# A perceiver layer on one core: transposed context for 1024 rows, and two pairs of transposes in a row

**Profile.** How to read it: one execution, slowest core, us unless ns; L and a number is a source line. 1 busy time by engine, 2 the same in 40 slices (tenths; PEclk the granted TensorE clock), 3 DMA queues, 4 the chain that set the end, 5 groups by cost and what they waited for, 6 DMA issues and landing times.

```text
span 1507.8 us, 17635 instructions
## 1 busy us (share of the span) xinstructions
PE 1443.6 (96%) x7218; PEld 698.9 (46%) x7218; DVE 715.5 (47%) x1219; ACT 382.8 (25%) x605; POOL 2.4 (0%) x10
## 2 busy tenths in 40 slices
PE   5899999999999969999999999999999999999994
PEld 2644445445454434444555555444444444444442
DVE  1323324234242278865767775745787751003006
ACT  0212213112031122113444443112666653000003
POOL 0000000000000000000000000000000000000000
PEclk9899999999999989999999999999999999999997
DMA  9999988989859476664334433222566641111112
GB/s 378 399 391 379 388 308 339 384 315 371 328 231 379 191 280 227 222 242 153 125 120 140 133 119 112 61 79 56 161 184 186 190 117 53 39 39 39 39 32 111
DMA packets 103374, 303.05 MB, mean 201 GB/s; under 512 B 39928, under 2 KB 48504, under 8 KB 90488
## 3 DMA queue, kind: packets, MB, share of 16 engines
q1 hardware_dynamic: 101280, 294.60, 54.5%
q10 hardware_dynamic: 2016, 7.34, 1.2%
HBM read 277.27 MB, written 24.64 MB: 200 GB/s over the span
## 4 chain that ended last, share of the span: by engine, by line
PE 79%; issue 16%; DVE 2%; DMA 2%; ACT 1%; SPq 0%; DVEq 0%; POOLq 0%; POOL 0%; ACTq 0%
PE ps L798 15%; PE ps L921 14%; PE ps L742 12%; PE ps L784 7%; PE ps L874 7%; PE ps L655 6%; PE ps L696 6%; PE ps L673 4%; PE ps L676 2%; DMA ctx_sb<-in_ctx 2%; PE ps L724 2%; PE ps L820 1%; PE ps L838 1%; PE ps L775 1%; PE ps L638 0%
## 5 line engine op out<-in xcount | busy, mean ns | idle before, releaser
L798 PE MATMUL ps<-x2T,wqk_sb 128*128 128x512 f32 x512 | 224.1, 594 | 0.0
L934 PE MATMUL ps<-t_half,h_hi 128*128 128x512 f16 x512 | 194.0, 379 | 0.0
L934 PE MATMUL ps<-t_half,h_lo 128*128 128x512 f16 x512 | 194.0, 379 | 0.0
L742 PE MATMUL ps<-ctx_sb,attnT 128*64 128x512 f32 (+1 forms) x832 | 180.3, 593 | 0.0
L486 ACT ACTIVATE stg<-ps 128x512 f32<-128x512 f32 (+1 forms) x96 | 54.0, 562 | 392.5 <-PE ps L676 320.5
L798 PEld LDWEIGHTS ps<-x2T,wqk_sb 128*128 128x128 f32 x512 | 95.6, 190 | 112.9 <-issue 112.4
L1014 DVE COPY stg<-ps 128x512 f32<-128x512 f32 (+1 forms) x96 | 62.1, 647 | 146.2 <-PE ps L676 88.4
L921 PE MATMUL ps<-x3h,t_buf 128*128 128x512 f16 x512 | 120.9, 379 | 0.0
L921 PE MATMUL ps<-x3l,t_buf 128*128 128x512 f16 x512 | 120.9, 379 | 0.0
L874 PE MATMUL ps<-wo_sb,oT 128*128 128x512 f32 x256 | 113.2, 599 | 0.3 <-ACT oT L558 0.3
L742 PEld LDWEIGHTS ps<-ctx_sb,attnT 128*64 128x64 f32 (+1 forms) x832 | 58.9, 137 | 115.4 <-issue 108.6
(11 more groups left out here) (162 smaller groups left out, 1423.9 us busy)
## 6 DMA issues: line engine op xcount, KB each, us to landing
ctxT<-in_ctxT SPq DMA_DIRECT2D x64, 896.0 KB, 19.2
ctx_sb<-in_ctx SPq DMA_DIRECT2D x16, 2048.0 KB, 10.0
ctx_sb<-in_ctx SPq DMA_DIRECT2D x8, 4096.0 KB, 17.3
ctx_sb<-in_ctx SPq DMA_DIRECT2D x8, 3072.0 KB, 19.7
w_scan<-in_w1t SPq DMA_DIRECT2D x32, 512.0 KB, 4.9
w_buf<-in_w1t SPq DMA_DIRECT2D x32, 512.0 KB, 3.6
w_scan<-in_w2t SPq DMA_DIRECT2D x32, 512.0 KB, 4.6
t_dram<-t_out SPq DMA_DIRECT2D x64, 256.0 KB, 2.0
```

The costliest lines, as they stand in the source:

```text
L742: ins = mm(bank(ea + hf)[C * b:C * b + C, :], attnT[0:w, slots[mt], C * b:C * b + C], ctx_sb[0:w, mt, b, hf * BANK:hf * BANK + BANK], star ...
L798: ins = mm(bank(b0 + hf), wqk_sb[:, w, c, :], x2T[:, c, hf * BANK:hf * BANK + BANK], start=(c == 0), stop=(c == NC - 1))
L934: ins = mm(bank(t), part[:, t * P:t * P + P], t_half[:, hc % 8, :], start=(hc == 0 and n == 0), stop=(hc == HC - 1 and n == 1))
```

**Old kernel.**

| quantity | before |
| --- | --- |
| median of 3 runs | 1510.58 us |
| profiled execution, its own time | 1509.63 us |
| span in the trace | 1507.8 us |
| TensorE busy | 1443.6 us (96%) |
| VectorE busy | 715.5 us (47%) |
| ScalarE busy | 382.8 us (25%) |
| matmuls, lines 655, 673, 676, 696, 742: share of the chain that ended last | 6%, 4%, 2%, 6%, 12% |
| load of one ctxT chunk, issue to landing | 896 KB, median 19.2 us |

**Task.**

```python
# x: (16, 64, 1024), ctx: (16, 1601, 1024)
x1 = layernorm(x)
energy = einsum('bcn,bmn->bcm', x1, ctx)
attn = softmax(energy, axis=-1)
attn = attn / (1e-9 + attn.sum(axis=1, keepdims=True))
x_r = einsum('bcm,bmn->bcn', attn, ctx)
t = x1 - (einsum('oc,bcn->bon', conv_w, x_r) + conv_b[None, :, None])
x = x + x1 + relu(batchnorm(t))      # mean and variance over b and n
x = x + differential_attention(layernorm(x), Wq, Wk, Wv, Wo, ...)   # 8 heads, 64 x 64 causal
x = x + quantize(ternary_linear(gelu(ternary_linear(layernorm(x), W1)), W2))
```

**Change tried.** TM goes from 7 to 8, so 1024 rows of transposed context come from memory, and a chunk of ctxT grows from 896 to 1024 columns of two batches; its slots go from 8 to 6. Row block 7 is no longer transposed on TensorE: 10 pairs are left of 12. The pairs go two at a time: the transposes of two pairs, then the energies of two earlier ones, with stg four deep and a second pair of PSUM banks for every other pair. In the first tile the loads of context blocks and of ctxT chunks alternate, and so do chunk_energies and the pairs. In later tiles the loads are put in another order too, the first transposes wait for both other groups of blocks at once, and VectorE takes the statistics of the next tile ahead of its copies.

```diff
-TM = 7
+TM = 8
 TW = TM * P
 AW = P + 2
-SLOTS = 8
-
-N_GROUPS = ((7, 8), (9, 10), (11, 12), (0, 1, 2, 3), (4, 5, 6))
+SLOTS = 6
+
+N_GROUPS = ((8, 9), (10,), (11, 12), (0, 1, 2, 3), (4, 5, 6, 7))
 PV_GROUPS = N_GROUPS
 LAST_GROUPS = ((0, 1, 2, 3), (6, 7, 8), (9, 10), (4, 5), (11, 12))
 G = len(N_GROUPS)
-UNITS = ((7, 8, 9), (10, 11, 0), (12,), (1, 2, 3), (4, 5, 6))
+UNITS = ((8, 9, 10), (11, 0, 1), (12,), (2, 3, 4), (5, 6, 7))
 LAST_UNITS = ((0, 1, 2), (3, 6, 7), (8, 9, 10), (4, 5, 11), (12,))
 U = len(UNITS)
 SINGLES = [(mt, half) for mt in range(TM, MT) for half in range(2)]
-PAIRS = SINGLES[:2] + [("wide", c) for c in range(NC)] + SINGLES[-2:]
+PAIRS = [("wide", c) for c in range(NC)] + SINGLES[-2:]
 E = len(PAIRS)
...
-        stg = sb("stg", [P, 2, 2, BANK], 160 * KB)
+        stg = sb("stg", [P, 4, 2, BANK], 152 * KB)
...
+        def pair_bank(p, e, b):
+
+            return 6 + b if e % 2 == 0 else 4 - 4 * (p % 2) + b
...
-            load_T(0, range(NC))
-            for g in range(3):
-                load_N(0, g)
+            load_N(0, 0)
+            load_T(0, range(0, 4))
+            load_N(0, 1)
+            load_T(0, range(4, 6))
+            load_N(0, 2)
             sp.dma_start(sw[:, :], small_w).then_inc(small_in, 16)
             sp.dma_start(lam_sb[:, 0:4 * D], lambdas.partition_broadcast(P)).then_inc(lam_in, 16)
+            load_T(0, range(6, NC))
             load_T(1, range(0, 4))
             load_N(0, 3)
+            load_T(1, range(4, 6))
             load_N(0, 4)
-            load_T(1, range(4, NC))
             for p in range(NT - 1):
+                load_T(p + 1, range(6, NC))
                 if p + 2 < NT:
-                    load_T(p + 2, range(0, 4))
-                for g in range(G):
+                    load_T(p + 2, range(0, 2))
+                for g in range(4):
                     sp.wait_ge(pv_done, G * p + g + 1)
                     load_N(p + 1, g)
                 if p + 2 < NT:
-                    load_T(p + 2, range(4, NC))
+                    load_T(p + 2, range(2, 4))
+                sp.wait_ge(pv_done, G * p + G)
+                load_N(p + 1, 4)
+                if p + 2 < NT:
+                    load_T(p + 2, range(4, 6))
...
-                    if E * p + e >= 2:
-                        act.wait_ge(e_done, E * p + e - 1)
+                    if E * p + e >= 4:
+                        act.wait_ge(e_done, E * p + e - 3)
                     act.wait_ge(act_tr, pair_no(p, e) + 1)
-                    A(stg[:, e % 2, 0, 0:n], bank(6, n), ACT.Copy).then_inc(act_tr_out, 1)
+                    A(stg[:, e % 4, 0, 0:n], bank(pair_bank(p, e, 0), n), ACT.Copy).then_inc(act_tr_out, 1)
...
                 if e == 0:
                     pe.wait_ge(ctx_in[0], 16 * p + 16)
-                    if p:
-                        pe.wait_ge(at_out, U * p)
-                if e in (2, 4):
+                if e == (4 if p == 0 else 0):
                     pe.wait_ge(ctx_in[1], 16 * p + 16)
+                if e == (6 if p == 0 else 0):
                     pe.wait_ge(ctx_in[2], 32 * p + 32)
+                if e == 0 and p:
+                    pe.wait_ge(at_out, U * p)
+                if e == 1 and p:
+                    pe.wait_ge(cv_free, 2 * p)
                 for b, (s_out, s) in enumerate(((act_tr_out, act_tr), (dve_tr_out, dve_tr))):
-                    pe.wait_ge(s_out, n)
+                    pe.wait_ge(s_out, n - 1 if e else n)
                     for i in range(4):
                         if kind == "wide":
-                            ins = pe.transpose(bank(6 + b)[:, i * P:i * P + P], ctx_sb[:, 8 + i, b, a * P:a * P + P], ident)
+                            ins = pe.transpose(bank(pair_bank(p, e, b))[:, i * P:i * P + P], ctx_sb[:, 8 + i, b, a * P:a * P + P], ident)
                         else:
                             w, c = width(kind), 4 * a + i
-                            ins = pe.transpose(bank(6 + b)[:, i * w:i * w + w], ctx_sb[0:w, kind, b, c * P:c * P + P],
+                            ins = pe.transpose(bank(pair_bank(p, e, b))[:, i * w:i * w + w], ctx_sb[0:w, kind, b, c * P:c * P + P],
                                                ident[0:w, 0:w])
...
-            def pairs_of(p):
-                for e in range(1, E):
-                    pair_transposes(p, e)
-                    if e < E - 1:
-                        pair_energies(p, e - 1)
-                pair_energies(p, E - 2)
+            def two(what, p, e):
+                what(p, e)
+                what(p, e + 1)
+
+            def later_pairs(p):
+                for e in range(4, E, 2):
+                    two(pair_transposes, p, e)
+                    two(pair_energies, p, e - 2)
                 if p + 1 < NT:
                     put_x1T(p + 1)
-                pair_energies(p, E - 1)
+                two(pair_energies, p, E - 2)
...
-            chunk_energies(0, range(NC))
-            pair_transposes(0, 0)
-            pairs_of(0)
+            two(pair_transposes, 0, 0)
+            chunk_energies(0, range(0, 2))
+            two(pair_transposes, 0, 2)
+            two(pair_energies, 0, 0)
+            chunk_energies(0, range(2, 4))
+            two(pair_energies, 0, 2)
+            two(pair_transposes, 0, 4)
+            chunk_energies(0, range(4, 6))
+            two(pair_transposes, 0, 6)
+            two(pair_energies, 0, 4)
+            chunk_energies(0, range(6, NC))
+            two(pair_transposes, 0, 8)
+            two(pair_energies, 0, 6)
+            put_x1T(1)
+            two(pair_energies, 0, 8)
             for p in range(NT):
                 if p + 1 < NT:
                     chunk_energies(p + 1, range(0, 4))
...
                 weigh_ctx(p)
                 if p + 1 < NT:
                     chunk_energies(p + 1, range(4, NC - 1))
-                    pair_transposes(p + 1, 0)
+                    two(pair_transposes, p + 1, 0)
                     chunk_energies(p + 1, range(NC - 1, NC))
-                    pairs_of(p + 1)
+                    two(pair_transposes, p + 1, 2)
+                    two(pair_energies, p + 1, 0)
+                    later_pairs(p + 1)
...
                     residual(p - 1)
+                if p + 1 < NT:
+                    stats(p + 1)
                 for e, pair in enumerate(pairs(p)):
                     n = BANK if pair[0] == "wide" else 4 * width(pair[0])
-                    if E * p + e >= 2:
-                        V.wait_ge(e_done, E * p + e - 1)
+                    if E * p + e >= 4:
+                        V.wait_ge(e_done, E * p + e - 3)
                     V.wait_ge(dve_tr, pair_no(p, e) + 1)
-                    V.tensor_copy(stg[:, e % 2, 1, 0:n], bank(7, n)).then_inc(dve_tr_out, 1)
-                    if e == 0 and p + 1 < NT:
-                        stats(p + 1)
-                    if e == 4:
-                        V.wait_ge(e_done, E * p + 2)
+                    V.tensor_copy(stg[:, e % 4, 1, 0:n], bank(pair_bank(p, e, 1), n)).then_inc(dve_tr_out, 1)
+                    if e == 7:
+                        V.wait_ge(ctxT_used, NC * (p + 1))
                         own.done(V.tensor_reduce(mx4[:, 0:1], ps[:, ea * BANK:(ea + 2) * BANK], AX.X, ALU.max))
-                    if e == 6 and p + 1 < NT:
+                    if e == 5 and p + 1 < NT:
                         make_x1(p + 1)
```

More of the change, by code:

```diff
@@ L634, in put_x1T @@
                     if q:
-                        pe.wait_ge(s_out, n)
+                        pe.wait_ge(s_out, n - 1)
                     for i in range(4):
@@ L689, in pair_energies @@
                         out = bank(2)
-                    elif kind == TM:
-                        out = bank(4 * (p % 2) + 1)[:, TW - BANK:BANK]
                     else:
@@ L695, in pair_energies @@
                     for b in range(2):
-                        ins = mm(out[C * b:C * b + C, :], x1T[:, p % 2, c, C * b:C * b + C], stg[:, e % 2, b, i * w:i * w + w],
+                        ins = mm(out[C * b:C * b + C, :], x1T[:, p % 2, c, C * b:C * b + C], stg[:, e % 4, b, i * w:i * w + w],
                                  start=(c == 0), stop=(c == NC - 1))
                 ins.then_inc(e_done, 1)
-            def pairs_of(p):
-                for e in range(1, E):
-                    pair_transposes(p, e)
-                    if e < E - 1:
-                        pair_energies(p, e - 1)
-                pair_energies(p, E - 2)
+            def two(what, p, e):
[5 more added lines that the diff above has]
+                    two(pair_energies, p, e - 2)
                 if p + 1 < NT:
                     put_x1T(p + 1)
-                pair_energies(p, E - 1)
+                two(pair_energies, p, E - 2)
             def weights_T(p):
```

**Forecast.** TensorE's own work and the copies between its steps were taken to bound the later tiles, DMA close behind. 2 us at the second tile's start, 6 periods of 4 us and 4 us in the last tile's pairs: 30 us off, 1481 us, range 1470 to 1494.

**Outcome.** Change in run time: -1.7%.

The kernel after takes 1484.84 us (median of 4 runs, 1482.58 to 1485.72) against 1510.55 us before; the ratio is 0.9828, 95% interval 0.9811 to 0.9845. That is 25.7 us off.

The account below looks back on a forecast made before the run.

Parts of the forecast that it names:

- Two pairs fewer against longer chunks: Later cross-attention tiles: two pairs removed save 4.1 us, eight chunks longer by 128 columns cost 1.8 us; net 2.3 us per tile.
- Two pairs in a row: Later tiles: four banks and two pairs together regain most of 0.15 us per group, 20 groups, up to 3 us more.
- one of its two grounds: Energies: 512 columns cost 0.87 us where nothing alternates, against about half of 2.03 us in the alternating pairs.
- the other ground: Pairs of the later tiles: the transposes' weight loads are seen waiting for ScalarE's copies.
- TensorE and DMA nearly level: Later tiles: TensorE 57 to 60 us, DMA 56 us for 22.5 MB at 403 GB/s; about 58.5 us expected.
- The first tile's head start mostly lost: First tile's new order ends it some 10 us earlier; second tile's pairs wait for loads until about 100 us, against 102.0.
- the six periods of 4 us: Term of the sum for the cross-attention tiles: six tile periods, each 4 us shorter.
- the 38.5 MB: Start of the kernel: data loaded in all before the second tile's pairs can begin, lasting about 100 us.
- The way to the other side: Load queue: six slots and more bytes leave DMA gaps, tile 63 us or more, kernel about 1516 us; slower by over 0.2%: 0.04.

**Why the prediction was right, and where a step of it missed.**

The kernel got faster because a later cross-attention tile, which TensorE fills without a gap, went from 62.31 to 57.97 us. Of these 4.34 us, 2.38 come from reading 128 more transposed rows from memory instead of transposing them: with that alone a tile took 59.93 us and the kernel 1497.7 us against 1509.1. The other 1.96 us come from running the pairs two at a time: with the rest of the change in place and the pairs of the later tiles in single file a tile took 59.16 us and the kernel 1494.2 us, and with all of the change 57.97 and 1484.8 us. Of the 1.96 us, 10 changes between transposes and energies at 0.15 us make 1.5, and a wait of 0.44 us for the transposed x1 fell away.

- **Two pairs fewer against longer chunks, 2.3 us per tile.** Right: 2.38 us. The chunk energies of a tile went from 12.42 to 14.14 us by the two timelines, 1.72 us where the prediction had 1.8.
- **Two pairs in a row, up to 3 us per tile.** Right in kind, too large, and one of its two grounds was wrong. The prediction reckoned with most of 0.15 us for each of 20 groups. But a change between transposes and energies is what costs 0.15 us, and two in a row save only every other one, 8 to 10 in a tile; with 0.44 us of a wait for the transposed x1 that also fell away, this came to 1.96 us. The weight loads' waits for ScalarE's copies, the other ground, had no part in it: in single file with four banks the copies that the group of transposes looked at needs ended over 2 us before it began, and a pair still took 2.03 us. The profile put 24.3 us down to ScalarE's copies there as well, so these were not waits that cost time.
- **TensorE and DMA nearly level, 58.5 us per tile.** The tile took 57.97 us, without idle time on TensorE from the third tile to the seventh, so TensorE set it. DMA was indeed close: with two chunks moved back in the queue, which let the second tile's pairs begin 6.6 us earlier, the two tiles after it waited 1.50 and 1.57 us for their blocks.
- **The first tile's head start mostly lost, 2 us left of it.** The mechanism was right, the second tile's pairs waiting for loads, and here the sum missed. The first tile ended 10.2 us earlier, as forecast, but the second tile's pairs began at 107.0 us and not at about 100 us: 5.0 us later than before instead of 2 us earlier, 7 us off. Of the six periods of 4 us, the first brought 1.9 us, as TensorE's granted clock was 0.50 when it went on behind the stall (2.6 us more in the first groups), and the other five 21.7 us together; the last tile, from its pairs on, brought 5.7 us instead of 4. That makes 24.3 us by the end of the cross-attention in the two traces, where 30 us were forecast; between the medians it is 25.7 us. By the windows of 20 us, 39.4 MB had been moved by 100 us, more than the 38.5 MB that the prediction had reckoned. By that count some of it was of loads sent later, a 4 MB one already at 79.5 us, and from 98 to 106 us the rate was 197 to 303 GB/s against about 420 before. Moving 2.1 MB of loads for the third tile behind these blocks brought the start to 100.4 us, so the order of the queue makes part of it. What slowed the rate is not shown.
- **Where the head start came from** was mistaken. The prediction gave it to the first tile's new order; with the old order put back the first tile ended at 86.8 us instead of 87.3, and the kernel took 1484.6 us. With the longer transposed copy alone, in the old order and with the pairs in single file, it ended at 87.2 us, against 97.4 us before: it came with the 128 more rows from memory and the block groups that go with them.
- **The way to the other side**, that six slots leave gaps in the loads and a tile takes 63 us, did not come about: with six slots and single banks a tile took 59.93 us.

Transposes work on 128*128 and energies on 128*64, and each change between them cost 0.15 us, with no copy to wait for. It does not take a transpose: in the kernel after the ordinary 128*128 matmuls that turn the softmax into weights start 0.52 us behind the last 128*64 matmul, as the transposes do, where a step from one line to another at 128*64 takes 0.42 us. The Trainium skill's page "TensorEngine Tiling (Array Packing)", section "Key Properties", says: "Changing tiling mode (not just tile) drains the TensorE". The trace agrees.

**What to carry to other kernels.**

Where an engine alternates between two kinds of matmul, compare the advance of a lone group with that of two in a row: what the two save against twice the lone one is the price of a change. A wait that the profile puts down to a copy is to be held against the end of the copy that is needed; it need not cost anything. A head start in the first tile is worth only what the loads for the second can follow, so count what stands in the queue ahead of the first wait; when that queue is full, moving a load not needed for long behind the needed ones moves the stall, and part of it may return a tile later.

**What was not expected of the hardware.**

The stall did more than last. Windows of 2 us of the kernel after (length; busy PE, PEld, DVE, ACT, POOL; granted clock, DMA share, GB/s):

```profile
94.00:96.00 2.00, 0.00 (x0) 0.00 (x0) 0.00 (x0) 0.00 (x0) 0.00 (x0) 0.83 1.03 432
...
100.00:102.00 2.00, 0.00 (x0) 0.00 (x0) 0.00 (x0) 0.00 (x0) 0.00 (x0) 0.50 1.04 197
...
106.00:108.00 2.00, 1.03 (x5) 1.06 (x6) 0.00 (x0) 0.00 (x0) 0.00 (x0) 0.50 0.99 414
108.00:110.00 2.00, 2.00 (x12) 2.00 (x11) 0.69 (x1) 0.74 (x2) 0.00 (x0) 0.50 1.00 418
```

TensorE's last matmul before the stall ended near 92.6 us; the granted clock fell to 0.50, 1.2 GHz instead of 2.4, and was still there when work resumed. The first two groups of transposes took 3.6 us instead of 1.9, and the chunk behind them 2.75 us instead of 1.87: about 2.6 us on top of the 14.37. The Trainium skill's page "TensorE: Matmul & The Clock Gate", section "What's actually happening", has an idle TensorE at 1.2 GHz, which agrees.

The DMA rate fell to 197 GB/s with the engines still counted as busy, and came back as the blocks landed. Such a dip shows in other tiles too (205 GB/s from 156 to 158 us at a DMA share of 0.95, with TensorE at work), so it isn't the stall's own. What was moving then, the runs don't tell apart.
